# Moving two normalisations, a residual scaling and a bias between the engines of a graph network with experts

## The chip, the cores and the metric

The kernel runs on one core of one Trainium2 chip. The metric is the device time of one execution in microseconds (us), median of three runs. Five engines work side by side, each through its own list of instructions in order, and they wait for each other on semaphores: TensorE (PE in the profile; PEld is its weight load), VectorE (DVE), ScalarE (ACT), GpSimd (POOL) and SyncE (SP), which here only issues DMAs.

## The reference

`x` is 128 graphs of 128 nodes with 256 features, `adj` a 128x128 adjacency for each graph.

```python
# layer 0, graph part
xn  = layernorm(x)                               # per node, over 256 features
agg = epsilon * xn + adj @ xn
h   = silu(rmsnorm(agg @ W1 + b1, rms_weight))   # 1024 wide
x   = x + h @ W2 + b2
# layer 0, expert part
tok = layernorm(x)
out = tok + sum over the two chosen of 8 experts: weight_e * (gelu(tok @ w1[e] + b1[e]) @ w2[e] + b2[e])
x   = x + out
```

## The kernel before

Graphs are taken four at a time: 32 groups (`GB = 4`, `NG = 32`), and a group is 512 node rows, kept as four tiles of 128 rows x 256 features. All products with W1, W2 and the experts' weights are made of three matmuls each (helper `three`, lines 1253 to 1255), with operands split in a high part (`act_hi`, a rounded copy by ScalarE) and a low part (`act_lo`, the difference, by VectorE).

Every engine runs a function `body(it)` for `it` from -1 to 38. Body `it` handles three groups at once: `g = it` goes through the graph network, `q = it - 1` is normalised and sent to the router, and `n = it + 1` is prepared (transposed adjacency, aggregation). I call the stretch from the first `scaled(0)` of group g to that of the next group **stage g**. In a stage the hidden layer runs in eight columns j:

- PE `hidden(j)` fills bank `A`; DVE `scaled(j)` (line 1076) writes `y`; ACT `silu(j)` (758) and `high(j)` (764) write `y` and `act_hi`; DVE `low(j)` (1081) writes `act_lo`; PE `project(j)` adds to the banks `O`.
- Between them PE does, in this order, `adjacency` (1336) after `hidden(1)`, `tokens(0)` (1387) after `hidden(4)`, `tokens(1)` after `hidden(5)`, `logits` (1394) after `hidden(6)`, `aggregate(0)` and `aggregate(1)` (1352) after `project(4)` and `project(5)`, and `gram_rows` (three matmul triples on `agg_hi`, `agg_lo`) before or after `project(7)`.
- DVE writes the normalised rows of group q (`xn2`, line 1107), those of group n (`xn`, 1121) and the scaled residual (`x2`, 1130), each as four instructions of 128x256. ACT copies the transposed adjacency out of its bank (`adjT`, 788) and the transposed tokens (`xT`, 777).
- POOL takes the powers -1/2 (`rstd` at 708 and 712, `rrms` at 694), adds epsilon times the identity to the adjacency (`add_eps`, 636), adds `b2` to the rows in `x_in` (683), and issues indirect DMAs: `scatter` (654) sends token rows to the experts' lists, `gather` (668) brings results back.

From group 10 on a stage also holds four to eight blocks of 256 expert rows (`burst(it)` is true where there are at least four); then `gram_rows` comes after `project(7)` and the sums and their statistics are made among the blocks of the same body, where in earlier stages they stand at the head of the next. Stages 15 to 30 also finish an old group: before `low(7)` DVE calls `combine` twice (lines 887 and 890, two instructions each), which needs gathered rows and `res`, the scaled residual that SP stored (`x2d`, line 559) and loaded again (`load_res`, line 493). SP issues both only after `x2` of group q has been scaled. Stages 6, 12, 18, 24 and 30 hold the routing of a chunk of groups, the stage behind each its slots (`place_slots`).

Of the kernel before, what the change touches and what calls it, by code (L numbers as in the profile page):

```python
# [213 lines left out]
def gnn_moe_kernel(nc, x, adj, eps, W1, b1, rms_w, W2, b2, router_w, w1, eb1, w2, eb2, out):  # L214
# [24 lines left out]
    with ExitStack() as ctx:  # L239
# [56 lines left out]
        down = sb("down", [P, GB])  # L296

# [67 lines left out]
        for name in ["rb", "adj_sb", "silu", "act_hi", "xT_sb", "agg_hi", "agg_sb", "gelu", "gelu_hi", "bT_hi", "tanh",  # L365
                     "W_hi", "W1T_a"]:
            sem(name)
        for name in ["ones", "cols", "gram", "W_lo", "W1T_v", "epsI", "diag", "x2", "st1", "ag1", "ve1", "st2n", "ag2", "ve2", "updown", "res",
                     "xn", "xn2", "y", "act_lo", "agg_lo", "P", "ms1", "ms2",
                     "lg", "ra", "rc", "gelu_lo", "bT_lo", "yb", "part", "part2", "sum"]:  # L370
            sem(name)
        for name in ["pow1", "pow2", "powr", "xb", "eps"]:
            sem(name)
# [239 lines left out]
        def _(pool):  # L613
# [18 lines left out]
            def add_eps(g):  # L632
                if g < 2:
                    pool.wait_ge(S["epsI"], 1)
                pool.wait_ge(S[f"adj{g % 2}"], 16 * uses(g, 2))
                pool.tensor_tensor(adj_in[:, g % 2, :, :], adj_in[:, g % 2, :, :],
                                   eps_ident[:, :].unsqueeze(1).broadcast_to([P, GB, N]), ALU.add).then_inc(S["eps"], 1)

# [32 lines left out]
            def body(it):  # L671
# [43 lines left out]
            add_eps(0)  # L715
# [4 lines left out]
        def _(act):  # L720
# [31 lines left out]
            def body(it):  # L752
# [19 lines left out]

                def copy_xT(c):
# [10 lines left out]
                if nxt:  # L784
                    act.wait_ge(S["adjT"], n + 1)
                    if n >= 1:
                        act.wait_ge(S["agg"], K(n - 1, KC - 1))
                    act.activation(adjT[:, :, :].rearrange("p b n -> p (b n)"), X[0][:, :], ACT.Copy).then_inc(S["adj_sb"], 1)
# [754 lines left out]
```

## Time and profile before

| | before |
|---|---|
| median of three runs (lowest to highest) | 1950.8 us (1948.22 to 1951.44) |
| the profiled execution, its span on the core | 1939.45 us, 1937.2 us |
| PE busy | 1690.1 us (87%) |
| DVE busy | 1340.6 us (69%) |
| ACT busy | 905.9 us (47%) |
| POOL busy | 756.0 us (39%) |

A busy share is a mean over stretches that are limited by different engines, and a matmul's end is modelled, so 87% does not say how near PE is to its limit. What counts is where PE stands still, and what ended each such wait.

### The profile page before, as it was taken

How to read it: one execution, taken by the hardware profiler on the slowest of the kernel's cores; microseconds unless marked ns; L12 is line 12 of the kernel's file. 1: busy time of each engine (PE TensorE's matmuls, PEld its weight loads, DVE VectorE, ACT ScalarE, POOL GpSimd, SP SyncE). 2: the span in 40 equal slices, each digit the busy share in tenths (PEclk: the TensorE clock that was granted, in tenths of full speed). 3: DMA queues.
4: the chain of work that ended last, by engine and by line, in shares of the span. 5: the costliest groups of instructions: out<-in, count | busy, mean ns of one | idle time of the engine just before them, and what ended most of it. 6: DMA issues, size and time to landing. Idle time of an engine off the chain costs nothing. (4 is left out here: it accounts for less than half of the span.)

```text
span 1937.2 us, 33793 instructions
## 1 busy us (share of the span) xinstructions
PE 1690.1 (87%) x11751; PEld 1543.1 (80%) x11751; DVE 1340.6 (69%) x2919; ACT 905.9 (47%) x1519; POOL 756.0 (39%) x689
## 2 busy tenths in 40 slices
PE   6999988789999999999989999989899988588871
PEld 5887877679988998888878888888888887587861
DVE  3777777557777766778777777787777776356563
ACT  1554443335555554554544555444455544344540
POOL 2112211661102571333476122256632237474265
PEclk7999999989999999999999999999999998898996
DMA  6345442434435656534565444456645457698895
GB/s 204 135 159 192 146 136 71 147 104 146 138 110 191 211 168 204 177 129 159 189 239 198 165 158 161 154 180 220 216 162 178 127 180 260 246 306 293 306 374 188
DMA packets 189961, 359.69 MB, mean 186 GB/s; under 512 B 20528, under 2 KB 98272, under 8 KB 189664
## 3 DMA queue, kind: packets, MB, share of 16 engines
q1 hardware_dynamic: 164976, 290.37, 44.5%
q0 software_dynamic: 24576, 67.14, 10.2%
q8 instruction: 94, 1.54, 0.3%
q14 instruction: 75, 0.61, 0.1%
q10 hardware_dynamic: 240, 0.03, 0.0%
HBM read 344.88 MB, written 154.14 MB: 258 GB/s over the span
## 5 line engine op out<-in xcount | busy, mean ns | idle before, releaser
L1253 PE MATMUL O<-W_hi,act_hi 128*128 128x256 f32 x1024 | 303.3, 296 | 25.1 <-DVE act_lo L1081 24.6
L668 POOL DMA_INDIRECT late<-ys,slot x256 | 261.7, 1022 | 161.1 <-issue 86.4
L654 POOL DMA_INDIRECT xs<-late,slot x256 | 262.2, 1024 | 111.5 <-issue 75.7
L1081 DVE TENSOR_TENSOR act_lo<-y,act_hi 128x512 fp32r<-128x512 f32 x256 | 236.0, 922 | 86.7 <-ACT act_hi L764 84.9
L1254 PE MATMUL O<-W_lo,act_hi 128*128 128x256 f32 x1024 | 287.7, 281 | 0.0
L1255 PE MATMUL O<-W_hi,act_lo 128*128 128x256 f32 x1024 | 287.5, 281 | 0.0
L758 ACT ACTIVATE y<-y,cols 128x512 f32<-128x512 f32 x256 | 184.4, 720 | 193.8 <-DVE y L1076 192.7
L827 ACT ACTIVATE gelu<-F,b_of 128x256 f32<-128x256 f32 x340 | 142.8, 471 | 249.7 <-PE F L1255 198.0
L1253 PE MATMUL F<-bT_hi,w_in 128*128 128x256 f32 x680 | 213.9, 315 | 23.4 <-DMA w_in<-w1d 22.7
L1253 PE MATMUL A<-agg_hi,W_hi 128*128 128x512 f32 x512 | 213.9, 418 | 18.7 <-DVE y L1076 17.9
L1253 PEld LDWEIGHTS O<-W_hi,act_hi 128*128 128x128 f32 x1024 | 194.6, 190 | 36.2 <-DVE act_lo L1081 32.8
L873 DVE TENSOR_TENSOR late<-A,b_in 128x512 f32<-128x512 f32 x148 | 102.0, 689 | 164.0 <-PE A L1255 149.0
L1253 PE MATMUL A<-w_in,gelu_hi 128*128 128x256 f32 x592 | 173.7, 293 | 43.7 <-issue 28.9
L694 POOL TENSOR_TENSOR rrms<-ms,neg_half 128x4 f32<-128x4 f32 x32 | 36.6, 1142 | 429.9 <-DVE ms L1053 429.9
L1255 PE MATMUL A<-agg_hi,W_lo 128*128 128x512 f32 x512 | 204.2, 399 | 0.0
L1254 PE MATMUL A<-agg_lo,W_hi 128*128 128x512 f32 x512 | 203.9, 398 | 0.0
L1076 DVE SCALAR_TENSOR_TENSOR y<-A,cols,rb 128x512 f32<-128x512 f32 x256 | 189.2, 743 | 18.6 <-issue 9.9
L1254 PEld LDWEIGHTS O<-W_lo,act_hi 128*128 128x128 f32 x1024 | 195.4, 191 | 2.9
L1255 PE MATMUL F<-bT_hi,w_in 128*128 128x256 f32 x680 | 195.0, 287 | 0.0
L1254 PE MATMUL F<-bT_lo,w_in 128*128 128x256 f32 x680 | 195.0, 287 | 0.0
L1255 PEld LDWEIGHTS O<-W_hi,act_lo 128*128 128x128 f32 x1024 | 194.7, 190 | 0.0
L1255 PE MATMUL A<-w_in,gelu_lo 128*128 128x256 f32 x592 | 170.7, 288 | 0.0
(166 smaller groups left out, 3994.4 us busy)
## 6 DMA issues: line engine op xcount, KB each, us to landing
w_in<-w1d SPq DMA_DIRECT2D x170, 512.0 KB
w_in<-w2d SPq DMA_DIRECT2D x170, 512.0 KB
xb<-xs SPq DMA_DIRECT2D x170, 256.0 KB, 3.5
ys<-late SPq DMA_DIRECT2D x170, 256.0 KB, 3.7
b_in<-b2d SPq DMA_DIRECT2D x170, 128.0 KB
x_in<-in_x_dram SPq DMA_DIRECT2D x32, 512.0 KB, 6.2
xn2d<-xn SPq DMA_DIRECT2D x32, 512.0 KB, 3.1
x2d<-x SPq DMA_DIRECT2D x32, 512.0 KB, 3.6
```

The source lines that it names most:

```text
L654: pool.indirect_dma_start(xs_dram[c % 2], bass.IndirectOffsetOnAxis(ap=slot[:, c % 3, t, k:k + 1], axis=0), xst[:, g % 3, b, :], None).the ...
L668: pool.indirect_dma_start(yg[:, u % 4, k, :], None, ys_dram[c % 2], bass.IndirectOffsetOnAxis(ap=slot[:, c % 3, (g - g0) * GB + b, k:k + 1 ...
L694: pool.tensor_tensor(rrms[:, :], ms[:, 1, :], neg_half[:, :], ALU.pow).then_inc(S["powr"], 1)
L758: act.activation(y[:, J(g, j) % NA, :], y[:, J(g, j) % NA, :], ACT.Silu, scale=rms_w_col[:, j:j + 1]).then_inc(S["silu"], 1)
L827: act.activation(gelu[:, f, :], F[1][:, f * BS:(f + 1) * BS], ACT.Gelu, bias=b1_of[:, f, plan.row_of(m):plan.row_of(m) + 1]).then_inc(S["g ...
L873: dve.tensor_tensor(yb[:, n % 2, :, :], src[:, :].rearrange("p (t d) -> p t d", t=BT), b2_in[:, n % 2, :].unsqueeze(1).broadcast_to([P, BT ...
L1076: dve.scalar_tensor_tensor(out=y[:, J(g, j) % NA, :], in0=A[j % 2][:, :], scalar=b1_col[:, j:j + 1], in1=rb[:, :], op0=ALU.add, op1=ALU.mu ...
L1081: dve.tensor_tensor(act_lo[:, J(g, j) % NA, :], y[:, J(g, j) % NA, :], act_hi[:, J(g, j) % NA, :].bitcast(F32), ALU.subtract).then_inc(S[" ...
L1253: pe.matmul(dst, hi, m_hi, start=start, stop=False, skip_group_check=True)
L1254: pe.matmul(dst, hi, m_lo, start=False, stop=False, skip_group_check=True)
L1255: return pe.matmul(dst, lo, m_hi, start=False, stop=stop, skip_group_check=True)
```

## The change

Four things change at once.

1. ScalarE applies both norms and the residual scaling, each still as four 128x256 instructions, now `Identity` with a scale and a bias per partition. Their biases are made by small DVE instructions on 128x4 (`shift_rows`, `shift_sums`).
2. The sum of epsilon times the identity is made by VectorE as it copies the transposed adjacency out of its bank; ScalarE's copy and GpSimd's `add_eps` go.
3. `b2` is written by ScalarE into the two banks `O` (`fill_bias`) before `project(0)`, whose first matmul now adds instead of overwriting; GpSimd's addition to `x_in` goes. Two matmuls in the setup write the banks once.
4. ScalarE's list is put in another order around the moved work.

```diff
@@ GpSimd body @@
-                if n < NG:
-                    if n + 1 < NG:
-                        add_eps(n + 1)
-                    pool.wait_ge(S["xn"], GB * (n + 1))
-                    if n == 0:
-                        pool.wait_ge(S["b2_row"], 16)
-                    pool.tensor_tensor(x_in[:, n % 3, :, :], x_in[:, n % 3, :, :],
-                                       b2_row[:, :].unsqueeze(1).broadcast_to([P, GB, D]), ALU.add).then_inc(S["xb"], 1)
@@ ScalarE, new functions @@
+                def fill_bias():
+                    if g >= 1:
+                        act.wait_ge(S["x2"], 2 * g)
...
+                    for h in range(2):
+                        act.activation(O[h][:, :].rearrange("p (t d) -> p t d", t=2), b2_row[:, :].unsqueeze(1).broadcast_to([P, 2, D]),
+                                       ACT.Copy).then_inc(S["b2_fill"], 1)
+                def norm_rows():
+                    act.wait_ge(S["down1"], n + 1)
+                    if n >= 1:
+                        act.wait_ge(S["ss"], n)
+                    for t in range(GB):
+                        act.activation(xn[:, t, :], x_in[:, n % 3, t, :], ACT.Identity, scale=rstd[:, 0, t:t + 1],
+                                       bias=down1[:, t:t + 1]).then_inc(S["xn"], 1)
+                def norm_sums():
+                    act.wait_ge(S["updown"], 2 * (q + 1))
...
+                        act.activation(xn2[:, t, :], x2[:, t, :], ACT.Identity, scale=rstd[:, 1, t:t + 1],
+                                       bias=down[:, t:t + 1]).then_inc(S["xn2"], 1)
+                def residual():
+                    act.wait_ge(S["xn2"], GB * (q + 1))
...
+                        act.activation(x2[:, t, :], x2[:, t, :], ACT.Identity, scale=up[:, t:t + 1],
+                                       bias=down[:, t:t + 1]).then_inc(S["res"], 1)
@@ VectorE body, after scaled(1) @@
+                if nxt:
+                    dve.wait_ge(S["adjT"], n + 1)
+                    if n >= 1:
+                        dve.wait_ge(S["agg"], K(n - 1, KC - 1))
+                    dve.tensor_tensor(adjT[:, :, :], X[0][:, :].rearrange("p (b n) -> p b n", b=GB),
+                                      eps_ident[:, :].unsqueeze(1).broadcast_to([P, GB, N]), ALU.add).then_inc(S["adj_sb"], 1)
+                if prv and burst(q):
+                    shift_sums(q)
+                if nxt and burst(q):
+                    shift_rows(n)
@@ TensorE project(0) and setup @@
+                        pe.wait_ge(S["b2_fill"], 2 * (g + 1))
...
+                for h in range(2):
+                    pe.matmul(O[h][:, :], ident[:, :], W1T[:, 2 * h:2 * h + 2, :].rearrange("p j d -> p (j d)"), start=True, stop=True, skip_group_check=True)
```

In stages without a burst the small DVE instructions come after `low(1)` instead. The two places below are in stage 22, which has five expert blocks. First VectorE's list before, from `block_out` of the last block of the stage before (`late<-F`) to `low(4)`:

```order
L873 TENSOR_TENSOR late<-F,b_in 128x512
L1076 SCALAR_TENSOR_TENSOR y<-A,cols,rb 128x512
L1081 TENSOR_TENSOR act_lo<-y,act_hi 128x512
L1076 SCALAR_TENSOR_TENSOR y<-A,cols,rb 128x512
L1081 TENSOR_TENSOR act_lo<-y,act_hi 128x512
L1107 TENSOR_SCALAR xn<-x,mean_var,rstd 128x256 x4
L1110 TENSOR_SCALAR up<-rstd 128x4
L1111 SCALAR_TENSOR_TENSOR down<-mean_var,rstd 128x4
L1076 SCALAR_TENSOR_TENSOR y<-A,cols,rb 128x512
L1081 TENSOR_TENSOR act_lo<-y,act_hi 128x512
L1121 TENSOR_SCALAR xn<-x_in,mean_var,rstd 128x256 x4
L1076 SCALAR_TENSOR_TENSOR y<-A,cols,rb 128x512
```

The same place in VectorE's list now:

```order
L892 TENSOR_TENSOR late<-F,b_in 128x512
L1107 SCALAR_TENSOR_TENSOR y<-A,cols,rb 128x512
L1129 TENSOR_TENSOR adjT<-X,eps_ident 128x512
L1089 TENSOR_SCALAR up<-rstd 128x4
L1090 SCALAR_TENSOR_TENSOR down<-mean_var,rstd 128x4
L1083 SCALAR_TENSOR_TENSOR down<-mean_var,rstd 128x4
L1112 TENSOR_TENSOR act_lo<-y,act_hi 128x512
L1107 SCALAR_TENSOR_TENSOR y<-A,cols,rb 128x512
```

The passes of four have left the list, and four instructions now stand between `scaled(1)` and `low(0)`.

ScalarE's list before, in the same stage, from `silu(0)` to `high(4)`:

```order
L758 ACTIVATE y<-y,cols 128x512
L764 ACTIVATE act_hi<-y 128x512
L788 ACTIVATE adjT<-X 128x512
L758 ACTIVATE y<-y,cols 128x512
L764 ACTIVATE act_hi<-y 128x512
L777 ACTIVATE xT<-X 128x512
L758 ACTIVATE y<-y,cols 128x512
L764 ACTIVATE act_hi<-y 128x512
L758 ACTIVATE y<-y,cols 128x512
L764 ACTIVATE act_hi<-y 128x512
L777 ACTIVATE xT<-X 128x512
```

And now, from `high(0)` to the residual; `xn<-x` is `norm_sums`, `xn<-x_in` is `norm_rows`, `x<-x` is `residual`:

```order
L766 ACTIVATE O<-b_row 128x512 x2
L743 ACTIVATE y<-y,cols 128x512
L749 ACTIVATE act_hi<-y 128x512
L783 ACTIVATE xn<-x,down,rstd 128x256 x4
L743 ACTIVATE y<-y,cols 128x512
L749 ACTIVATE act_hi<-y 128x512
L796 ACTIVATE xT<-X 128x512
L743 ACTIVATE y<-y,cols 128x512
L749 ACTIVATE act_hi<-y 128x512
L774 ACTIVATE xn<-x_in,down,rstd 128x256 x4
```

Here fourteen instructions have come in for one that left, counting the residual's four behind `copy_xT(1)`; `silu(2)` no longer stands behind the first copy of `xT`.

## Rows read from the trace of the kernel before

**Rows 1.** PE's waits, 540 to 1605 us: total us, times, longest

```profile
PE X L1253 <- DVE agg_lo L1167: 22.2, 18, 1.5
PE O L1253 <- DVE act_lo L1081: 22.0, 17, 2.2
...
PE A L1253 <- DVE y L1076: 4.1, 8, 1.0
PE A L1253 <- DMA w_in<-w2d: 1.2, 1, 1.2
```

**Rows 2.** PE's waits, 80 to 341.8 us, stages 1 to 7

```profile
PE A L1253 <- DVE y L1076: 10.3, 11, 1.1
PE X L1253 <- DVE agg_lo L1167: 7.7, 7, 3.3
```

**Rows 3.** Timeline, end of stage 8: start, us, engine, line, operation, wait before

```profile
377.94 1.27 POOL L636 TENSOR_TENSOR adj_in<-adj_in,eps_ident 128x512 f32<-128x512 f32 x1
379.16 2.34 POOL L683 TENSOR_TENSOR x_in<-x_in,b_row 128x1024 f32<-128x1024 f32 x1
...
383.27 1.22 PE L1403 MATMUL X<-diag,ones 128*128 128x512 f32 x1 [8.66 <-DVE diag L1059]
```

**Rows 4.** Line 1081 (`low`): ns least, median, longest; first and last start

```profile
L1081 DVE TENSOR_TENSOR act_lo<-y,act_hi x256: 673/691/4452, 52.4 to 1604.9; 128x512 fp32r<-128x512 f32 x128
```

**Rows 5.** Timeline of stage 22, GpSimd

```profile
1108.73 2.40 POOL L683 TENSOR_TENSOR x_in<-x_in,b_row 128x1024 f32<-128x1024 f32 x1 [6.57 <-DVE xn L1121]
```

**Rows 6.** Timeline of stage 22, VectorE

```profile
1099.41 0.68 DVE L1081 TENSOR_TENSOR act_lo<-y,act_hi 128x512 fp32r<-128x512 f32 x1
...
1109.23 2.46 DVE L1081 TENSOR_TENSOR act_lo<-y,act_hi 128x512 fp32r<-128x512 f32 x1
...
1118.71 0.48 DVE L887 SCALAR_TENSOR_TENSOR late<-late,weight 128x256 f32<-128x256 f32 x1 [1.57 <-DMA late<-ys,slot]
...
1123.67 0.68 DVE L1167 TENSOR_TENSOR agg_lo<-X,agg_hi 128x512 fp32r<-128x512 f32 x1
```

**Rows 7.** Timeline of stage 22, TensorE: project(0), logits, project(7), gram

```profile
1101.16 0.28 PE L1253 MATMUL O<-W_hi,act_hi 128*128 128x256 f32 x1
...
1110.87 0.51 PE L1394 MATMUL X<-cols,xT 128*128 128x8 f32 x4
...
1122.56 0.28 PE L1254 MATMUL O<-W_lo,act_hi 128*128 128x256 f32 x1
1122.67 0.28 PE L1255 MATMUL O<-W_hi,act_lo 128*128 128x256 f32 x1
1124.41 0.50 PE L1253 MATMUL X<-agg_hi,G_hi 128*128 128x512 f32 x1 [1.46 <-DVE agg_lo L1167]
```

**Rows 8.** Groups by line and shape: busy us, mean ns of one, idle before

```profile
L758 ACT ACTIVATE y<-y,cols 128x512 f32<-128x512 f32 x256 | 184.4, 720 | 193.8 <-DVE y L1076 192.7
...
L764 ACT ACTIVATE act_hi<-y 128x512 fp32r<-128x512 f32 x256 | 161.8, 632 | 8.1
...
L827 ACT ACTIVATE gelu<-F,b_of 128x256 f32<-128x256 f32 x340 | 142.8, 471 | 249.7 <-PE F L1255 198.0 <-DVE gelu_lo L1188 51.6
...
L1107 DVE TENSOR_SCALAR xn<-x,mean_var,rstd 128x256 f32<-128x256 f32 x128 | 52.0, 467 | 0.0
```

**Rows 9.** Timeline of stage 22, ScalarE: `high(1)` and the first xT copy

```profile
1100.29 0.63 ACT L764 ACTIVATE act_hi<-y 128x512 fp32r<-128x512 f32 x1
1104.76 0.60 ACT L777 ACTIVATE xT<-X 128x512 f32<-128x512 f32 x1 [3.84 <-PE X L1387]
```

**Rows 10.** DMA issues of stage 22: count, KB, us from issue to landing

```profile
late<-x2d SPq DMA_DIRECT2D x1, 512.0 KB, 4.8
```

**Rows 11.** Timeline of stage 2, VectorE: `down` is written

```profile
124.84 0.16 DVE L1111 SCALAR_TENSOR_TENSOR down<-mean_var,rstd 128x4 f32<-128x4 f32 x1
```

**Rows 12.** Timeline of stage 2, TensorE: the first logits matmuls

```profile
131.96 0.40 PE L1394 MATMUL X<-cols,xT 128*128 128x8 f32 x3
```

**Rows 13.** Timeline of the start, TensorE: the first aggregation

```profile
30.86 0.55 PE L1352 MATMUL X<-adjT,xn 128*128 128x128 f32 x1 [0.78 <-ACT adjT L788]
```

More of the change, by code:

```diff
@@ L364, in gnn_moe_kernel @@
             sem(name)
-        for name in ["rb", "adj_sb", "silu", "act_hi", "xT_sb", "agg_hi", "agg_sb", "gelu", "gelu_hi", "bT_hi", "tanh",
+        for name in ["rb", "b2_fill", "xn", "xn2", "res", "silu", "act_hi", "xT_sb", "agg_hi", "agg_sb", "gelu", "gelu_hi", "bT_hi", "tanh",
                      "W_hi", "W1T_a"]:
             sem(name)
-        for name in ["ones", "cols", "gram", "W_lo", "W1T_v", "epsI", "diag", "x2", "st1", "ag1", "ve1", "st2n", "ag2", "ve2", "updown", "res",
-                     "xn", "xn2", "y", "act_lo", "agg_lo", "P", "ms1", "ms2",
+        for name in ["ones", "cols", "gram", "W_lo", "W1T_v", "epsI", "diag", "x2", "st1", "ag1", "ve1", "st2n", "ag2", "ve2", "updown", "adj_sb",
+                     "down1", "y", "act_lo", "agg_lo", "P", "ms1", "ms2",
                      "lg", "ra", "rc", "gelu_lo", "bT_lo", "yb", "part", "part2", "sum"]:
             sem(name)
-        for name in ["pow1", "pow2", "powr", "xb", "eps"]:
+        for name in ["pow1", "pow2", "powr"]:
             sem(name)
@@ L792, in body @@
                 if prv:
-                    copy_xT(0)
+                    norm_sums()
                 if gnn:
@@ L799, in body @@
                     high(3)
-                if prv:
-                    copy_xT(1)
+                if nxt:
+                    norm_rows()
                 if gnn:
@@ L804, in body @@
                     high(4)
+                if prv:
+                    copy_xT(1)
+                    residual()
+                if gnn:
                     silu(5)
                     high(5)
-                if gnn:
                     silu(6)
@@ L1060, in rms_diagonal, with shift_rows, shift_sums @@
                                   rrms[:, :].unsqueeze(2).broadcast_to([P, GB, N]), ALU.mult).then_inc(S["diag"], 1)
+            def shift_rows(n):
+                dve.wait_ge(S["pow1"], n + 1)
+                dve.scalar_tensor_tensor(out=down1[:, :], in0=mean_var[:, 0, :, 0], scalar=-1.0, in1=rstd[:, 0, :],
+                                         op0=ALU.mult, op1=ALU.mult).then_inc(S["down1"], 1)
+            def shift_sums(q):
+                dve.wait_ge(S["pow2"], q + 1)
+                dve.tensor_scalar(up[:, :], rstd[:, 1, :], 1.0, None, ALU.add).then_inc(S["updown"], 1)
+                dve.scalar_tensor_tensor(out=down[:, :], in0=mean_var[:, 1, :, 0], scalar=-1.0, in1=rstd[:, 1, :],
+                                         op0=ALU.mult, op1=ALU.mult).then_inc(S["updown"], 1)
             def body(it):
@@ L1100, in body @@
                     low(1)
-                if prv:
-                    dve.wait_ge(S["pow2"], q + 1)
-                    if q >= 1:
-                        dve.wait_ge(S["norm_out"], 16 * q)
-                        dve.wait_ge(S["xT"], K(q - 1, KC - 1))
-                    for t in range(GB):
-                        dve.tensor_scalar(xn2[:, t, :], x2[:, t, :], mean_var[:, 1, t, 0:1], rstd[:, 1, t:t + 1],
-                                          ALU.subtract, ALU.mult).then_inc(S["xn2"], 1)
-                    dve.tensor_scalar(up[:, :], rstd[:, 1, :], 1.0, None, ALU.add).then_inc(S["updown"], 1)
-                    dve.scalar_tensor_tensor(out=down[:, :], in0=mean_var[:, 1, :, 0], scalar=-1.0, in1=rstd[:, 1, :],
-                                             op0=ALU.mult, op1=ALU.mult).then_inc(S["updown"], 1)
+                if prv and not burst(q):
+                    shift_sums(q)
+                if nxt and not burst(q):
+                    shift_rows(n)
                 if gnn:
@@ L1125, in body @@
                     low(3)
-                if prv:
-                    dve.wait_ge(S["updown"], 2 * (q + 1))
-                    dve.wait_ge(S["xn2"], GB * (q + 1))
-                    for t in range(GB):
-                        dve.tensor_scalar(x2[:, t, :], x2[:, t, :], up[:, t:t + 1], down[:, t:t + 1], ALU.mult, ALU.add).then_inc(S["res"], 1)
                 if placed is not None:
```

44 lines of the change are left out of this document (18 added, 26 removed).

## The prediction

> **What bounds the kernel now.** I first read what TensorE waits for, since it is the engine that hardly stops: in the 1065 us that hold stages 12 to 31 its waits on VectorE sum to 22.2 + 22.0 + 4.1 = 48.3 us [rows 1]. The reader is to see that this is under 5% of the stretch, in 43 short waits: TensorE's own work sets the time, and a change can win only these waits. In stages 1 to 7 they are 10.3 + 7.7 us [rows 2]. The third place is GpSimd: at the end of stage 8 (and likewise 9) TensorE stands 8.66 us for `diag`, while GpSimd, behind 24 indirect DMAs, still adds epsilon and `b2` before it takes the power that `diag` needs [rows 3].
>
> Then I asked why VectorE is late. Line 1081 takes 0.691 us in the median, but up to 4.452 [rows 4]. The timeline shows when: GpSimd adds `b2` at 1108.73 for 2.40 us [rows 5], and the `low` that VectorE starts at 1109.23 takes 2.46 us [rows 6]. At the stage's end VectorE waits for gathered rows until 1118.71, then does its combines, `low(7)` and the statistics, and writes the last `agg_lo` at 1123.67; TensorE, done with `project(7)`, waits 1.46 us for it [rows 6, 7]. The gathers were issued late because GpSimd first waited 6.57 us for `xn` in order to add `b2` [rows 5]. All three causes are touched by the change.
>
> The Trainium skill (SBUF — State Buffer, section "SBUF: two separate sides") says that VectorE and GpSimd share a port pair as an exclusive lock, which a VectorE operation with two SBUF inputs takes against a GpSimd operation that reads SBUF. By that rule, the trace agrees: the stretched `low` reads `y` and `act_hi` and ends only after the addition.
>
> **What the change costs and gives, step by step.** Estimates are against the profiled execution, 1939.45 us.
>
> *A. Stages 12 to 31.* VectorE loses three passes of four. One kind is busy 52.0 us over 32 groups, 1.6 us a pass [rows 8], so about 4.9 us a stage go; one 512-wide operation (0.69) and three small ones (0.16 each [rows 11]) come. GpSimd's two additions go, and with them the stretched `low` and the late gather. So I take all of the 22.0 and 4.1 as removable and ask what is late next. It is `res`: load and store of the scaled residual are issued behind ScalarE's `residual`, and landing takes 4.8 us from issue [rows 10]. ScalarE has to reach it first. A 128x256 pass there is not in the trace. The near row is Gelu of that width with one pointer operand, 0.471 us, two of them together 142.8/170 = 0.84, so 0.37 apart [rows 8]. `Identity` here has two pointers: `silu` with one takes 0.720 where `high` without takes 0.632, so a pointer is 0.09 [rows 8]; from SBUF I take 0.60 long and 0.50 apart, a pass of four 3 x 0.50 + 0.60 = 2.1 us. Low end: 0.37 apart, 1.6 us.
>
> Timetable of stage 22: `high(1)` ends 1100.92 [rows 9]; `norm_sums` to 1103.0; `silu(2)`, `high(2)` to 1104.3 (1.35 for the two); the first `xT` copy stays at 1104.76 [rows 9], to 1105.36; `silu(3)`, `high(3)` to 1106.7; `norm_rows` to 1108.8; `silu(4)`, `high(4)` to 1110.1; second copy 1110.7; `residual` 1112.8. TensorE wants `logits` at 1110.87 [rows 7]: 0.2 us of slack, which is thin. Residual at 1112.8, an issue and a store ahead of the load (0.5) and 4.8 bring `res` at 1118.1, against 1118.71 for the first combine now [rows 6]: 0.6 earlier. So 0.9 of the 1.46 us stays in each of the 16 stages with a combine (15 to 30). The three of them with routing have another 1.8 us of VectorE work between combine and `low(7)`: 2.7 us each. Left: 13 x 0.9 + 3 x 2.7 = 19.8; won: 48.3 - 19.8 = 28.5 us. A wait costs more than is counted, since it is counted from a matmul's end: one is 0.28 long, but the next starts 0.11 behind it [rows 7], so 0.17 more for each of the 24 waits that vanish: 4.1. Together **-32.6**.
>
> New costs in these stages: VectorE's four instructions stand ahead of `low(0)`, which ends at 1100.09 for a `project(0)` at 1101.16 [rows 6, 7], 1.07 of slack for 0.69 + 3 x 0.16 = 1.17; queued behind them are `low(0)` and, on TensorE, `project(0)`. Bounds 0 and 1.2 a stage; 0.1 x 20 = **+2.0**. The filling of `O` is two ScalarE passes of about 0.6 between `high(0)` and `silu(1)`, in place of the adjacency copy; it ends long before `project(0)` and costs nothing there. It can't be below nothing.
>
> *B. Stages 8 and 9.* 1.27 + 2.34 us of GpSimd go from ahead of the power [rows 3], 3.5 with the overlap; but the chain starts at the statistics, which now stand behind the adjacency addition (+0.65). -2.9 twice: **-5.8**.
>
> *C. Stages 1 to 7*, where the statistics of the sums stand in the same body. `down` is written at 125.00 [rows 11]; now it comes 0.65 later, but without a pass of `xn2` ahead (1.6 by the mean [rows 8]), so near 124.05. ScalarE then does `norm_sums` 2.1, `silu`, `high` 1.35, copy 0.6, 1.35, `norm_rows` 2.1, 1.35, copy 0.6: 9.4, so `xT` is whole at 133.45, and `logits`, now at 131.96 [rows 12], comes 1.5 later. ScalarE is the bound here: 1.5 x 7 = +10.5. Won: of the 10.3 us for `y`, seven waits of 1.1 at a stage's start stay, 2.6 go; of the 7.7 for `agg_lo` 5.0 go (the routing's and the stretched ones) [rows 2]. **+2.9**.
>
> *D. Start.* The first aggregation, at 30.86 [rows 13], now waits for the addition (0.65), the small bias (0.2) and a ScalarE pass (2.1) in line, where before these lay beside each other; with the two setup matmuls **+3.2**.
>
> *E. Tail.* In stage 31 the loads for the last scatters are issued behind the residual; by the same timetable it ends 0.8 later than on VectorE: **+0.8**.
>
> Sum: -32.6 + 2.0 - 5.8 + 2.9 + 3.2 + 0.8 = -29.5. The profiled execution lies 0.6% below the median; on the median 1950.8 - 30 = 1921 us.
>
> The Trainium skill (ScalarE: Activation LUTs, section "What ACT_TABLE_LOAD costs") gives an ACTIVATE 186 ns + 0.833 ns per element, 93 ns more per pointer operand, with 93 ns of overlap back to back. By it (an estimate) four take 2.06 us and the sum is as above; by the Gelu row's spacing it would be 17 us better. No row of this trace shows the form itself.
>
> **Rivals.**
> - *ScalarE's passes are as quick as the Gelu row* (1.6 us). Two passes less 0.95 us ahead of `logits` give 6.6 in stages 1 to 7, and `res` lands 1.2 earlier, of which 0.8 counts in 13 stages: 10.4. Then -29.5 - 17 = -46.5: 1904. For it: the row; against: the pointer's 0.09. 0.20.
> - *Gathers stay late*, held by something else (free slots, stored blocks): all 22.2 and some 12 of the 22.0 stay. A gives 14 + 2: 1940. For it: waits for several semaphores show only the last; against: GpSimd idle before its addition. 0.16.
> - *ScalarE becomes the bound everywhere*: slower. Its place is the chain before `logits`, with 0.2 us of slack. Each 0.1 us of spacing beyond 0.50 adds 0.8 us (two passes of four) in each of 31 stages, 25 us. At 0.80 it is +74 - 29.5, 1995. It decides from 0.62. Three more pointer reads, or a fill of `O` that stalls behind TensorE's writes, would do it. 0.08.
> - *Nothing is gained*: waits removed return as TensorE's next wait, on weights or rows. Against: the wait on `w2d`, 1.2 us once [rows 1], is far smaller than those on VectorE. 0.06.
> - The forecast: 0.50, its own range 1910 to 1932.
>
> **How the numbers follow.** Likeliest 1921. The range 1898 to 1942 takes in the forecast and the first two rivals, and leaves out the slow one. Within 0.2% (3.9 us) counts as no change, about what a measurement of this kernel can tell. Faster 0.50 + 0.20 + 0.16 = 0.86; same 0.06; slower 0.08.
>
> **What would show it.** Right: no `low` over 0.8 us; TensorE's waits for `act_lo` under 4 us in stages 12 to 31, those for `agg_lo` near 20, led by the load of `x2d`; the 8.66 us near 5.8; the new ScalarE passes 0.50 apart; in stages 1 to 7 new waits of TensorE for ScalarE at `logits`. Wrong: waits at `logits` in stages 10 to 31 too, at `project(0)`, or at `tokens(0)` over 1 us each; or combines that still wait for gathered rows.

## The result and the profile after

The changed kernel took 1896.28 us in the median of four runs (1892.59 to 1901.16), the one before 1949.51 us (1942.4 to 1951.44). The ratio is 0.9735, with a 95% interval of 0.970 to 0.977. The direction was as forecast, the size was not: 1921 us was predicted, and the range ended at 1898.

Of the 53 us between the medians, 38.3 lie between the two profiled executions (1939.45 and 1901.16 us; spans 1937.2 and 1898.8). The other 15 come from where those two stood: the one before 10.1 us below its median, the one after 4.9 above. The stages 0 to 30 alone differ by 48.7 us; the profile of before had the shortest start (49.8 us) of all the profiles in this document, and one of the shortest tails. I cut both spans where the first `y` of a stage starts and where the last one ends. "Half clock" is the time in which the records show TensorE's granted clock at 1.2 GHz in place of 2.4.

| stretch | before us | after us | difference | foretold | half clock before, after |
|---|---|---|---|---|---|
| start | 49.8 | 53.4 | +3.6 | +3.2 | 20, 20 |
| stages 0 to 7 | 292.0 | 294.8 | +2.8 | +2.9 | 3.4, 13.6 |
| 8, 9 | 89.2 | 84.2 | -5.0 | -5.8 | 18.5, 13.1 |
| 10, 11 | 109.6 | 110.4 | +0.8 | no term | 5.4, 3.9 |
| 12 to 30 | 1039.8 | 992.5 | -47.3 | -30.6 (with stage 31) | 27.3, 6.8 |
| 31 and tail | 356.8 | 363.5 | +6.7 | +0.8 | 88, 114 |

Three terms hold: the start, stages 0 to 7, and 8 and 9. Stages 12 to 30 gave 17 us more, and the tail took 7 us back.

TensorE's waits of the changed kernel in stages 12 to 30, 542.8 to 1535.2 us (us in total, times, longest), beside [rows 1]:

```profile
PE X L1274 <- DVE agg_lo L1188: 10.7, 13, 1.5
PE F L1284 <- DMA xb<-xs: 3.2, 3, 1.6
PE O L1274 <- DVE act_lo L1112: 2.9, 3, 1.0
PE A L1274 <- DVE y L1107: 2.3, 5, 1.1
```

What the engines were busy for in stages 12 to 30, before and after. Behind the stretch and its length stand TensorE, its weight load, VectorE, ScalarE and GpSimd (us, in brackets the instructions), then the granted clock, the DMA share and GB/s:

```profile
540.50:1580.30 1039.80, 968.84 (x6867) 890.59 (x6866) 772.10 (x1667) 541.27 (x895) 418.02 (x370) 0.99 0.53 174
```

```profile
542.80:1535.20 992.40, 949.44 (x6866) 879.45 (x6865) 664.49 (x1477) 654.27 (x1142) 343.01 (x333) 1.00 0.55 183
```

TensorE's waits for VectorE fell from 47.7 to 15.9 us here, and its busy time fell too, by 19.4 us for the same matmuls. That second part comes back in the account of the prediction.

What VectorE's combines waited for there, and then `low` over the whole kernel (ns least, median, longest), beside [rows 4]:

```profile
DVE late L906 <- DMA late<-x2d: 12.8, 11, 3.4
DVE late L906 <- DMA late<-ys,slot: 1.3, 1, 1.3
```

```profile
L1112 DVE TENSOR_TENSOR act_lo<-y,act_hi x256: 677/691/764, 56.1 to 1558.1; 128x512 fp32r<-128x512 f32 x128
```

No `low` is long any more. The same waits before were 3.7 us for `x2d` and 23.7 for gathered rows. So the gathers are in time now, and the load of the residual is what is late.

The timeline of stage 22 (start, us), ScalarE, with the three new passes of four, beside [rows 9]:

```profile
1081.27 2.07 ACT L783 ACTIVATE xn<-x,down,rstd 128x256 f32<-128x256 f32 x4
...
1086.79 2.07 ACT L774 ACTIVATE xn<-x_in,down,rstd 128x256 f32<-128x256 f32 x4
...
1090.04 0.58 ACT L796 ACTIVATE xT<-X 128x512 f32<-128x512 f32 x1
1090.52 2.06 ACT L789 ACTIVATE x<-x,down,up 128x256 f32<-128x256 f32 x4
```

VectorE and TensorE in the same stage, beside [rows 6, 7], and SP's load, beside [rows 10]:

```profile
1097.27 0.48 DVE L906 SCALAR_TENSOR_TENSOR late<-late,weight 128x256 f32<-128x256 f32 x1 [0.37 <-DMA late<-x2d]
...
1102.23 0.69 DVE L1188 TENSOR_TENSOR agg_lo<-X,agg_hi 128x512 fp32r<-128x512 f32 x1
```

```profile
1090.82 1.85 PE L1416 MATMUL X<-cols,xT 128*128 128x8 f32 x16
...
1102.97 0.50 PE L1274 MATMUL X<-agg_hi,G_hi 128*128 128x512 f32 x1
```

```profile
late<-x2d SPq DMA_DIRECT2D x1, 512.0 KB, 4.2
```

The timetable of the prediction can be laid over it. A pass of four takes 2.07 us (2.1 taken), the residual ends 1.76 us after `logits` starts (1.93 worked out), and `logits` waits for nothing. But the load lands 4.2 us after its issue and not 4.8. The combine starts 6.4 us after `logits`, where 7.2 was worked out and 7.84 stood before, and the row of the first Gram matmul carries no wait at all. Stage 22 is one of the better ones: over stages 15 to 30 the first combine starts 6.2 to 9.4 us after `logits`, 7.3 in the mean, and 7.6 to 11.7, 9.0 in the mean, before.

In stages 8 and 9 GpSimd's additions are gone. The chain that is left, end of stage 8, beside [rows 3]:

```profile
387.60 2.08 PE L1425 MATMUL X<-diag,ones 128*128 128x512 f32 x2 [5.14 <-DVE diag L1077]
```

Stage 2, TensorE, beside [rows 12], and the start, beside [rows 13]:

```profile
126.73 0.39 PE L1274 MATMUL O<-W_hi,act_hi 128*128 128x256 f32 x1 [0.75 <-DVE act_lo L1112]
130.25 0.66 PE L1409 MATMUL X<-ident,xn 128*128 128x128 f32 x4 [0.45 <-ACT xn L783]
137.02 1.95 PE L1416 MATMUL X<-cols,xT 128*128 128x8 f32 x16
```

```profile
34.69 1.65 PE L1374 MATMUL X<-adjT,xn 128*128 128x128 f32 x6 [2.96 <-ACT xn L774]
```

In stages 1 to 7 `logits` starts 14.9 us into the stage (13.6 to 14.3 before): the new waits are for `act_lo` and for ScalarE's norm.

### The profile page after: what moved, and what is told of

It reads as the page before. It is cut to its first block and busy times, and to the rows that moved or that the text cites. A ratio compares the mean times of both kernels' runs of the same rounds, so it can differ in the third digit from the quotient of the medians.

```text
span 1898.8 us, 33798 instructions
## 1 busy us (share of the span) xinstructions
PE 1684.3 (89%) x11755; PEld 1541.2 (81%) x11755; DVE 1169.5 (62%) x2599; ACT 1098.7 (58%) x1935; POOL 628.8 (33%) x625
## 5 line engine op out<-in xcount | busy, mean ns | idle before, releaser
L662 POOL DMA_INDIRECT late<-ys,slot x256 | 256.8, 1003 | 168.4 <-issue 85.2
L1112 DVE TENSOR_TENSOR act_lo<-y,act_hi 128x512 fp32r<-128x512 f32 x256 | 176.5, 690 | 149.0 <-ACT act_hi L749 149.0
L1274 PE MATMUL F<-bT_hi,w_in 128*128 128x256 f32 x680 | 215.6, 317 | 21.2 <-DMA w_in<-w1d 20.5
L1274 PE MATMUL A<-w_in,gelu_hi 128*128 128x256 f32 x592 | 176.1, 297 | 47.2 <-issue 31.3
L1275 PE MATMUL A<-w_in,gelu_hi 128*128 128x256 f32 x592 | 172.4, 291 | 0.0
```

The source lines that it names most:

```text
L662: pool.indirect_dma_start(yg[:, u % 4, k, :], None, ys_dram[c % 2], bass.IndirectOffsetOnAxis(ap=slot[:, c % 3, (g - g0) * GB + b, k:k + 1 ...
L1112: dve.tensor_tensor(act_lo[:, J(g, j) % NA, :], y[:, J(g, j) % NA, :], act_hi[:, J(g, j) % NA, :].bitcast(F32), ALU.subtract).then_inc(S[" ...
L1274: pe.matmul(dst, hi, m_hi, start=start, stop=False, skip_group_check=True)
L1275: pe.matmul(dst, hi, m_lo, start=False, stop=False, skip_group_check=True)
```

## The experiments

Each time is the median of the kernel's runs, with its ratio to the kernel before, run beside it (its medians there were 1942.9 to 1948.1 us).

### Which part gives the time

**GpSimd's additions alone.** The changed kernel with norms and residual put back on VectorE; the body of VectorE then reads as before, and `fill_bias` and the adjacency addition stay.

```diff
-                if prv:
-                    norm_sums()
...
+                    for t in range(GB):
+                        dve.tensor_scalar(xn2[:, t, :], x2[:, t, :], mean_var[:, 1, t, 0:1], rstd[:, 1, t:t + 1],
+                                          ALU.subtract, ALU.mult).then_inc(S["xn2"], 1)
```

> One part alone: GpSimd's two additions are gone (epsilon added by VectorE as the adjacency leaves its bank, b2 filled into the projection's banks by ScalarE), while both norms and the residual stay three passes of four on VectorE. My theory: what hurt the kernel before was for the larger part GpSimd (the stretched `low`, the gathers behind the addition), so this alone gives about half of the 53 us, 22 to 32 us below before; no `low` over 0.8 us, combines no longer wait for gathered rows, TensorE's waits for `act_lo` in stages 12 to 30 fall from 22.0 to under 10, but those for `agg_lo` fall only to about 18, VectorE being as full as before and holding one 512-wide operation more. Rival: the relief of VectorE is what gives the time; then this alone gives no more than stages 8 and 9, 5 us, and the waits for `act_lo` stay near 20.

Measured: 1885.97 us, ratio 0.9714 (0.9679 to 0.9748). That is 58 us below before, against the 22 to 32 expected, and at least as much as the whole change took off: its four runs (1882.9 to 1889.65) all lie below those of the changed kernel (1892.59 to 1901.16), though the two ratios to before overlap. TensorE's waits for `agg_lo` fell to 11.2 us, not to 18. In the profiles stages 12 to 30 are 44.3 us shorter than before, stages 0 to 7 6.1, stages 8 and 9 5.8.

**The norms alone.** The three ScalarE passes, with both additions back on GpSimd and the adjacency copied by ScalarE:

```diff
+                    pool.wait_ge(S["xn"], GB * (n + 1))
...
+                    pool.tensor_tensor(x_in[:, n % 3, :, :], x_in[:, n % 3, :, :],
+                                       b2_row[:, :].unsqueeze(1).broadcast_to([P, GB, D]), ALU.add).then_inc(S["xb"], 1)
```

> The other part alone: both norms and the residual on ScalarE, while GpSimd keeps both additions and ScalarE the adjacency's copy. My theory: the addition of b2 still waits for `xn`, so the gathers still go out some 12 to 15 us into a stage, and VectorE's operations over it are still stretched; VectorE's relief takes part of the waits, 10 to 20 us below before, with combines that wait for gathered rows. Rival (VectorE's relief is everything): 40 to 50 us below before. A third possibility, that the two parts need each other: then this alone is within 5 us of before.

Measured: 1942.38 us, ratio 0.9985 (0.9966 to 1.0005): nothing in the whole. In its one profile stages 12 to 30 are 9.8 us shorter than before, stages 0 to 7 4.1 longer, and start and tail together 13 longer, both within what the other kernels' profiles show. `low` is still long (858 ns in the mean), and combines wait for gathered rows 34 times. The groups of `low` (busy us, mean ns) in the run above, without the additions, and in this one, with them:

```profile
L1105 DVE TENSOR_TENSOR act_lo<-y,act_hi 128x512 fp32r<-128x512 f32 x256 | 175.7, 686 | 85.5 <-ACT act_hi L749 85.4
```

```profile
L1134 DVE TENSOR_TENSOR act_lo<-y,act_hi 128x512 fp32r<-128x512 f32 x256 | 219.6, 858 | 146.6 <-ACT act_hi L765 146.5
```

So my theory, that each part gives a share, fell for the total. The time is GpSimd's. What of it is the stretching of VectorE's operations, and what the late gathers?

### Stretching and late gathers, each by itself

**Gathers held, norms on ScalarE.** The changed kernel with one wait ahead of the gathers:

```diff
+                if plan.at(plan.combine, it) and 0 <= q < NG:
+                    pool.wait_ge(S["xT_sb"], KC * (q + 1))
                 for g in plan.at(plan.combine, it):
                     gather(g)
```

> The changed kernel, with GpSimd holding the gathers of a stage until ScalarE has copied the second half of `xT`, which is 0.4 us before the moment at which they went out before; no addition is there, so nothing stretches. My theory: the combine then starts near 7.3 us after `logits` in place of 6.4, and each of 16 stages pays about that 0.9 us for `agg_lo`: 8 to 14 us slower than the changed kernel, TensorE's waits for `agg_lo` back near 20 us in stages 12 to 30. Rival (late gathers cost nothing, since the load of the residual or something else is as late): 0 to 3 us.

Measured: 1916.47 us, ratio 0.9861 (0.9825 to 0.9898), 20 us above the changed kernel. Stages 12 to 30 took 1008.6 us (+16), of which up to 7 are half clock (20.5 us of it, after 6.8). TensorE's waits rose from 10.7 to 18.5 us for `agg_lo` and from 2.9 to 10.8 for `act_lo`. But the first combine starts 7.5 us after `logits` in the mean, hardly later than the 7.3 without the hold. In stage 19 it is the second combine that waits, 2.69 us for gathered rows, and `low(7)` stands behind it; stages 19 and 25 take 9 of the 16 us.

**Additions on a tile of its own, norms on ScalarE.** GpSimd adds behind the gathers, twice a stage:

```diff
+                if 10 <= n < NG:
+                    pool.wait_ge(S["xn"], GB * (n + 1))
+                    for _ in range(2):
+                        pool.tensor_tensor(own[:, :, :], own[:, :, :],
+                                           ones[:, :].unsqueeze(1).broadcast_to([P, GB, P]), ALU.add).then_inc(S["own"], 1)
```

> The changed kernel, with two additions of 128x512 on GpSimd over a tile that nothing else uses, started in stages 9 to 30 when `xn` is whole, the moment at which b2 was added before; the gathers are out long before, so they are not held. It tells the price of the stretching alone. My theory: one or two VectorE operations a stage with two SBUF inputs end up to 2.5 us late, TensorE waits about 0.5 us more for `act_lo` in each, 5 to 15 us slower than the changed kernel. Rival: VectorE has by now so much slack at that place that a stretched `low` is absorbed: 0 to 3 us, with the stretched `low` still in the trace. Second rival: no operation is stretched at all, the cause of the 4.45 us being another.

Measured: 1904.49 us, ratio 0.9797 (0.9764 to 0.9831), 8 us above. Nine `low` and combine operations of VectorE were stretched by more than 0.4 us over their line's median, 9.9 us together (with three small ones of the routing 11.5); the kernel before has 52 of them, 77.8 us. In most stages `low` started in the last 0.1 us of the first addition and took its usual 0.69 us, and VectorE was busy in 46% of the additions' time, where it was in 90% before. They test little here, so they were repeated where VectorE is full.

**The same two with the norms on VectorE**, on the kernel of 1886 us. First the additions, three a stage as before (one when the adjacency lands, two when `xn` is whole), behind the gathers:

```diff
+                    if n + 1 < NG:
+                        pool.wait_ge(S[f"adj{(n + 1) % 2}"], 16 * uses(n + 1, 2))
+                    for i in range(3):
+                        if i == 1:
+                            pool.wait_ge(S["xn"], GB * (n + 1))
```

> Norms on VectorE and GpSimd's additions gone, but GpSimd adds again as often and as long as before (three 128x512 additions a stage over a tile of its own: one when the next adjacency has landed, two when `xn` is whole), behind the gathers, so that nothing waits for them; stages 8 and 9 are left free of it. Here VectorE is as full as it was before. My theory: VectorE's operations with two inputs fall on them again (77.8 us of stretching before, none in the changed kernel, and only 9.9 with the additions beside an emptier VectorE), and TensorE waits for some of it: 20 to 32 us slower than the 1886 us without them. Rival: stretching costs what it did in the changed kernel, 5 to 9 us, and the late gathers were the rest.

Measured: 1935.83 us, ratio 0.9943 (0.9908 to 0.9977): 50 us slower than without them, though nothing in the program waits for what they write; the ten runs lie between 1922.97 and 1945.92. It is not GpSimd's own next work that comes late: VectorE's waits for GpSimd's powers are 15.9 us in the whole kernel, and 17.1 without the additions. 82 VectorE operations are stretched, 72.8 us together; 41 of them are the norms and the residual, the passes that the change moves away. One place, GpSimd and VectorE (start, us):

```profile
1107.03 2.97 POOL L682 TENSOR_TENSOR own<-own,ones 128x512 f32<-128x512 f32 x2 [4.87 <-DVE xn L1160]
```

```profile
1106.86 0.74 DVE L1112 SCALAR_TENSOR_TENSOR y<-A,cols,rb 128x512 f32<-128x512 f32 x1
1107.52 1.34 DVE L1117 TENSOR_TENSOR act_lo<-y,act_hi 128x512 fp32r<-128x512 f32 x1
1108.79 2.33 DVE L1169 TENSOR_SCALAR x<-x,up,down 128x256 f32<-128x256 f32 x4
```

The reader is to see which of them is long. `y`, whose operands are a bank and one SBUF tile, runs across the start of the addition and takes its 0.74. That alone would say little, since it began first; but where `y` begins while an addition runs, 14 times in the run with the norms alone and 11 in the changed kernel with three additions, it takes at most 0.77 too. `low`, with two SBUF tiles, takes 1.34 for 0.69. The residual reads one tile only and is long too: 2.33 for the usual 1.4. TensorE's waits in stages 12 to 30 of this kernel, and without the additions:

```profile
PE O L1292 <- DVE act_lo L1117: 18.4, 12, 2.1
PE X L1292 <- DVE agg_lo L1206: 15.1, 16, 1.5
```

```profile
PE X L1280 <- DVE agg_lo L1194: 11.2, 12, 1.5
PE O L1280 <- DVE act_lo L1105: 4.9, 6, 1.0
```

Half clock there is 30.7 us, without the additions 6.8, so up to 12 of the 38 us by which stages 12 to 30 are longer can be the clock.

Then the hold, first at the same wait as above:

> Norms on VectorE and GpSimd's additions gone, with the gathers held until the second half of `xT` is copied, no addition. My theory: as in the changed kernel, where the same hold cost 20 us: 12 to 22 us slower than 1886 us. With the run that only adds it should make up the 53 us left between 1886 and before once stages 8 and 9 (5 us) are taken off; if both together give much less, the two need each other: the addition holds the gathers 2.4 us longer.

Measured: 1887.39 us, ratio 0.9709 (0.9679 to 0.9739), 1 us more than without the hold. But with VectorE's norms the second copy of `xT` is done earlier, the gathers went out 2.0 us ahead of `logits`, and they landed in time (stages 12 to 30 in 992.9 us, 995.5 without the hold). The run shows only that this much delay is free. So the hold was put on the bank before `logits`:

```diff
+                if plan.at(plan.combine, it) and 0 <= q < NG and it < NG:
+                    pool.wait_ge(S["hid"], J(it, 6))
```

> Norms on VectorE, GpSimd's additions gone, and the gathers held until the bank before `logits` is done, so that they go out 0.1 to 0.3 us after `logits` begins (0.4 before; the first hold of this kernel let them go at -2.0, which was too early to bring the late combine back). Theory that late gathers cost by themselves: the combine starts at 7.3 us or later behind `logits` in place of 6.1 to 7.2, stages 12 to 30 10 to 18 us longer, the whole near 1900. Rival (stretching was all of it): within 4 us of 1886.

Measured: 1905.26 us, ratio 0.9786 (0.9747 to 0.9825), 19 us more than without the hold; stages 12 to 30 are 15 us longer. The combines wait for the rows again; what they and TensorE waited for in stages 12 to 30:

```profile
DVE late L901 <- DMA late<-ys,slot: 21.9, 16, 2.9
```

```profile
PE X L1282 <- DVE agg_lo L1196: 17.1, 14, 1.5
```

**The three additions in the changed kernel**, with the same edit:

> The changed kernel, norms on ScalarE, with the same three additions a stage on GpSimd's own tile that cost 50 us with the norms on VectorE. Theory that stretching costs what VectorE has to do at that moment: with VectorE emptier, few of its operations are caught, 8 to 20 us slower than the changed kernel's 1896. Rival: the additions cost the same wherever the norms stand, 40 to 50 us.

Measured: 1912.92 us, ratio 0.9832 (0.979 to 0.9874), 17 us above the changed kernel, where they cost 50 with the norms on VectorE. 22.9 us of stretching against 72.8; VectorE was busy in 54% of the additions' time against 98%. What an addition on GpSimd costs depends on how much VectorE has to do at that moment.

**Both costs at once**: the three additions ahead of the gathers, norms on VectorE.

> Norms on VectorE, and GpSimd's three additions on a tile of its own, now ahead of the gathers as b2's was, so that they stretch VectorE's operations and also let the gathers out only behind `xn`; stages 8 and 9 are left free. The additions alone brought 50 us, the held gathers alone 19. If the two share the same idle time of TensorE, this comes to what before took less stages 8 and 9: 1936 to 1944 us. If they add, 1955 us. Should it stay near the 1936 us of the additions behind the gathers, the late gathers cost nothing once the additions are there.

Measured: 1951.33 us, ratio 1.0027 (1.0005 to 1.0049), 65 us above the kernel without them. 50 and 19 make 69: they nearly add. In the stages 0 to 30 of the profiles they do, 48 and 15 for 63. It is also 12 us more than before less stages 8 and 9 (1945 - 6); my three additions are busy 4.3 us a stage where the two before took 2.40 + 1.44, so this is no exact copy. It also keeps `fill_bias` and VectorE's adjacency addition, so those are not what made the kernel without GpSimd's additions fast. By these runs the 58 us are about 6 for stages 8 and 9, 15 to 19 for the late gathers, and the rest, 33 to 37, for the stretching; that last split is a difference, not a run.

### What is late next

**The load ahead of the stores.** In the changed kernel SP issues the load of the residual for the first combines before it waits for ScalarE's norm and residual:

```diff
+                early = [g for g in plan.at(plan.res_first, it) if g < q - 1]
+                for g in early:
+                    load_res(g)
                 if 0 <= q < NG:
                     sp.wait_ge(S["xn2"], GB * (q + 1))
```

> The changed kernel, with one move in SP's list: the load of the residual that a stage's first combines add to is issued ahead of the two stores that wait for ScalarE's norm and residual, not behind them. My theory (this load is what is late next): the combine starts at most 6.1 to 6.9 us after `logits` in all stages (now up to 9.4), VectorE's 12.8 us of waits for that load fall under 2, TensorE's 10.7 us for `agg_lo` in stages 12 to 30 fall to about 5, 4 to 8 us faster than the changed kernel. Rival: the gathers, or VectorE's own list, are as late as the load: 0 to 2 us.

Measured: 1889.01 us, ratio 0.9718 (0.9695 to 0.9741), 7 us faster. VectorE's list of waits has no `x2d` left, and TensorE's row in stages 12 to 30 is this, against 10.7 us:

```profile
PE X L1278 <- DVE agg_lo L1192: 4.6, 4, 1.5
```

**The same with the norms on VectorE:**

> The kernel in which only GpSimd's additions are gone (norms and residual on VectorE), with the early load of the residual. Beside the changed kernel with the same early load (stages 12 to 30 in 979.8 us) it tells what VectorE's relief is worth there once that load no longer waits. My theory: ScalarE's residual, later than VectorE's, hid what the relief gave; here stages 12 to 30 take 988 to 992 us (995.5 without the early load), so the relief is worth about 10 us, and the whole ends at 1879 to 1883 us. Rival: the relief is worth nothing at all, stages 12 to 30 in 980 to 983 us, the whole near 1872.

Measured: 1880.93 us, ratio 0.9683 (0.9661 to 0.9705). Stages 12 to 30 take 987.5 us, beside 979.8 with the norms on ScalarE. So VectorE's relief is worth 8 us there once that load is out of the way. While it is not, the difference is 3 (995.5 to 992.5), and that is no more than the changed kernel's own two profiles differ by (see below), so no gain is shown.

### The stages in which the norms cost

**Stages 0 to 9 back on VectorE**, by a condition `on_dve(it)` on the three passes:

> The changed kernel, with both norms and the residual back on VectorE in stages 0 to 9 only. There ScalarE's passes of four stood ahead of the copies of `xT`; stages 0 to 7 took 294.8 us in the changed kernel, 292.0 before, and 285.9 with GpSimd's additions gone and the norms on VectorE. My theory: it is those passes in those stages, so they fall to 286 us, with no stretch at half clock in stages 1 to 7 (13.6 us now) and nothing else moved: 8 to 9 us faster. Rival: the gain moves on into later stages' waits: under 4 us.

Measured: 1882.71 us, ratio 0.9694 (0.9669 to 0.972), 13.6 us faster than the changed kernel. Stages 0 to 7 took 283.3 us (-11.5), 8 and 9 82.0 (-2.2), 12 to 30 as before this edit (991.6). Half clock in stages 1 to 7 was 3.4 us where none was expected. They are also 2.6 us shorter than with the norms on VectorE throughout (285.9). There ScalarE makes its first copy of `xT` ahead of `silu(2)`, here behind `high(2)`, which belongs to part 4 of the change; what that order is worth by itself was not run.

**The last group back on VectorE:**

> The changed kernel, with the norm and the residual of the last group alone (the body after stage 31) back on VectorE. What follows the last projection took 343.0 us in the changed kernel, 334.6 before and 332.8 with the norms on VectorE. My theory: these eight ScalarE passes put the last routing, the last scatters and the loads behind them late, and a tail bound by transfers doesn't make it up: 6 to 9 us faster. Rival: the tail's length goes its own way from run to run, or the 2 us at its start are all there is: 0 to 3 us.

Measured: 1895.91 us, ratio 0.9742 (0.9714 to 0.9771): nothing, and the tail took 343.7 us. My theory of the tail fell.

**The changed kernel again:**

> The changed kernel once more, the same text. It shows how far the stretch behind the last projection (343.0 us in its first profile) and the stages before it repeat: I expect stages 0 to 30 to repeat within 2 us, and the rest anywhere from 333 to 344 us, as in the other kernels.

Measured: 1901.64 us, ratio 0.9752 (0.9708 to 0.9795). Stages 12 to 30 took 996.1 us, 3.6 more than in the first profile, with 3.4 us more at half clock; stages 8 and 9 took 80.9, 3.3 less, with 6.8 us at half clock for 13.1. Together stages 0 to 30 repeat to 0.4 us, and the tail took 342.1. Its median lies 5 us above the first one, so the differences from 1896 us above carry some 5 us each: the 8 us of the two additions could be 3.

**The edits together** (stages 0 to 9 and the last group on VectorE, early load), and then with VectorE in every stage whose statistics stand in the same body:

> The three edits together: norms and residual on VectorE in stages 0 to 9 and for the last group, on ScalarE between, and the early load of the residual. If the three theories hold and add up: -8 -7 -6, 1871 to 1880 us, below the 1886 us of the kernel in which only GpSimd's additions are gone. Rival: the parts share what they win, and it ends at 1884 to 1890.

> Early load, and norms and residual on VectorE in every stage whose statistics of the sums stand in the same body (0 to 10, 14, 20, 26), on ScalarE in the others. My theory: in stages 10, 14, 20 and 26 ScalarE's passes bring the same late `logits` and the same half clock as in stages 1 to 7; 3 to 5 us faster than the 1874 us of the version with stages 0 to 9 and the last group alone. Rival: VectorE's passes cost as much there, within 1 us of 1874.

Measured: 1874.11 us, ratio 0.9647 (0.9625 to 0.9669), and 1872.51 us, ratio 0.9643 (0.9618 to 0.9668). Both beat the changed kernel by more than 20 us. Against each other they are the same, so the second condition isn't shown to be worth anything in the whole. In one profile each, three of the four stages that it adds (10, 20, 26) are 1.3 to 1.5 us shorter and stage 14 is not; stages 19 and 29, which it doesn't touch, are 0.9 and 1.0 longer.

## Why the prediction was right or wrong

**Step A failed, in its size.** It foretold -30.6 us for stages 12 to 31; stages 12 to 30 gave -47.3 in one profile and -43.7 in the other. Two terms of its sum are at fault. The smaller one is what it said would stay: "0.9 of the 1.46 us stays in each of the 16 stages with a combine", 19.8 us in all; for `agg_lo` 10.7 stayed. The late load was the right mechanism (the early load takes the wait away), and stage 22's load landed 0.6 us sooner than the 4.8 us taken, and the residual itself ended 0.2 us sooner. But 5.2 us of the waits for `act_lo` and `y`, taken as gone, stayed. So the waits won are 31.8 us where 28.5 were foretold, and the count was 21 where 24 was foretold: nearly right, in part because two errors cancelled.

The larger fault is the time beyond the counted waits. The sum had 4.1 for it ("A wait costs more than is counted") and 2.0 of new costs against it, 2.1 net. It was 15.5 us: TensorE was busy 19.4 us less for the same matmuls, and its waits for anything but VectorE grew by 4. Part of that is the clock, a term missing from the sum. TensorE stood at half clock for 27.3 us of these stages before and for 6.8 after. The adjacency's matmuls of the kernel before start 109 ns apart at the full clock and 213 ns at half, so about half of that time is lost where it computes, and up to 10 us came back. In [rows 1] this can't be seen; it would have been in the granted clock of the stages. What the other 5 us or more are stays open.

The miss of 25 us between medians is not all step A's. Between the two profiles the sum is off by 9 us (-38.3 for -29.5); the other 15 are where the two profiled executions stood.

**Step A was also wrong in what it credited.** It opens with "VectorE loses three passes of four" and takes GpSimd's additions as a second cause of the same waits. The runs say: the passes alone 2 us in the whole (9.8 in stages 12 to 30 of the one profile), the additions alone 58 (44.3 there). The reading of [rows 5, 6], one stretched `low` and one late gather, was right; what I did not do was to sum the stretching, which the group of line 1081 before shows (busy us, mean ns):

```profile
L1081 DVE TENSOR_TENSOR act_lo<-y,act_hi 128x512 fp32r<-128x512 f32 x256 | 236.0, 922 | 86.7 <-ACT act_hi L764 84.9
```

It was busy 176.5 us after, so 59.5 us of VectorE's time was in that row's mean (922 ns, where the median is 691). How much of such time reaches TensorE is known from the additions on a tile of their own: 50 us of slowdown for 72.8 us of stretching with VectorE full.

**The norms' effect is a loss in the total.** They cost 9 us in stages 0 to 7 (294.8 against 285.9 with the norms on VectorE, the same to 0.1 us in every profile of either kind without additions there), and in stages 12 to 30 the 3 us that they won are within what two profiles of one kernel differ by. So the changed kernel owes its gain to parts 2 and 3 of the change, and part 1 cost it some 10 us (1896.28 us against 1885.97). It pays only between, in stages 12 to 30, and only with the load moved.

**B held**: 5.14 us of wait where 8.66 stood and 5.8 was foretold, and stages 8 and 9 together -5.0 and -8.3 us in the two profiles for -5.8. **C held** as a sum, +2.8 for +2.9, but not by its parts, and that is luck: it had "1.5 x 7 = +10.5" against gains of 7.6. The delay of `logits` is 0.6 to 1.3 us, and half clock (3.4 to 13.6 us) is up to 5 of the loss. The sign that it named, new waits for ScalarE at `logits`, hardly came (0.3 us in two). **D held**: two setup matmuls and a wait of 2.96 for 0.78 us; other profiles of kernels with the same start gave 53.3 to 58.0, so its size is not tighter than that. **E** can't be judged: the tail was 334.6 us before and 343.0 after, but over the eighteen profiles it went from 332.8 to 343.7, with a mean of 338.5 where the last group's norms stood on VectorE and 339.9 where they stood on ScalarE, and putting its norm back did nothing. What sets its length from run to run stays open.

Of the rivals, "passes as quick as the Gelu row" is out (0.49 apart, as assumed, not 0.37), and so are late gathers, a ScalarE bound and nothing gained. A new wait for ScalarE came at `tokens` in stages 1 to 7, below the 1 us that was named as the mark.

## What to carry to other kernels

An engine that is far from full can cost more than its own work: GpSimd's two additions, 3.8 us a stage, cost 58 us, in part since VectorE's operations stood still beside them, in part since the gathers and the powers stood behind them in GpSimd's own list. Where a line's mean is well above its median, multiply the difference by its count before anything else; and price such an addition by what the other engine has to do at that moment: the same three additions cost 17 us beside the emptier VectorE and 50 beside the full one. Look at the granted clock of the stages too, since waits alone explained 32 of the 47 us that stages 12 to 30 gave. Work that is moved to the emptier engine wins only where that engine's results aren't what is waited for next: here the same passes cost 9 us in the early stages, and won 8 later only once a load no longer waited for them.

## What the runs showed of the hardware

- A `low` that starts while GpSimd's addition runs ends 0.55 us behind the addition's end, from 0.03 us behind the addition's start to 0.35 us ahead of its end: at 1111.69 for an addition to 1111.13 in the kernel before, and at 1108.86 for one to 1108.32 in the run with additions on a tile of its own. It waits and then runs; it isn't slowed in proportion. Other operations end closer: the norms and the residual 0.15 us behind, the combines 0.28, a 128x4 one 0.03. A `low` that starts in the last 0.1 us of an addition takes its usual 0.69 us. No stretching is left where GpSimd adds nothing of that size.
- It goes the other way too. In the kernel before, an addition of 128x512 that starts 0.21 us before `low` takes 1.28 us, and `low` takes 1.62; one that starts 0.26 us after `low` takes 1.57 us, and `low` keeps its 0.68.
- Not only operations with two SBUF tiles are caught. The residual, `tensor_scalar` from one SBUF tile to SBUF with two scalars per partition, took up to 1506 ns for a median of 404 in the run with the additions behind the gathers, and up to 2470 for 401 before; `y`, which reads a bank and one tile, stayed between 734 and 760 ns. By the Trainium skill (SBUF — State Buffer, section "SBUF: two separate sides") the lock is taken by an operation in a 2-port mode too, and the trace fits it, though no row shows the mode in which the residual ran; the prediction had named only the two-input case.
- The residual's load of 512 KB lands 5.0 us after its issue before (median of 16 records). Issued behind the stores, it takes 4.0 to 4.7 where the gathers go out early, and 5.0, 5.5, 5.7 and 6.1 in four runs with later gathers, but 4.4 in the run that held them to `logits`. Issued ahead of the stores, it takes 6.5 to 7.2 and is still in time. What it collides with is not settled.
- Half clock doesn't follow the waits alone. In stages 1 to 7 a `logits` about 1 us later came with 13.6 us of it where 3.4 stood, and with the norms on VectorE it was 0 to 3.4. But in stages 12 to 30 the run with both costs at once had 13.7 us of it with 55 us of TensorE's waits for VectorE, and the kernel before 27.3 us with 48.
